# Ten tables instead of eight looked up by one-hot matrix products in a recommendation tower

### What does this kernel compute?

```python
e = jnp.stack([tbl_0[ids[:, 0]], tbl_1[ids[:, 1]], ..., tbl_26[ids[:, 26]]], axis=1)
interactions = jnp.einsum('bnd,bmd->bnm', e, e)
i, j = jnp.triu_indices(27, k=1)
z = interactions[:, i, j]
h = jnp.concatenate([z, dense_ctx], axis=1)       # 2048 x 367
h = jnp.maximum(h @ W_top1 + b_top1, 0.0)         # 367 x 512
h = jnp.maximum(h @ W_top2 + b_top2, 0.0)         # 512 x 256
y = h @ W_top3
```

### What was edited?

- Two features with tables of 1250 rows join the eight of 1000. Their tables are 10 chunks of 128 rows, so a look-up is 20 matmuls and a comparison covers 10 chunks; 17 features are still gathered.
- The staging buffer of the tables lies in the space that `inter`, `inter_h` and `inter_l` take later, so the clearing of `inter` waits for the last table. W1 is staged in `hid1`, `w2_sb` and `hid2`. The context goes to `inter` by DMA, without a buffer of its own and without ScalarE's copy.
- The ids of the looked-up features come one feature at a time into five buffers instead of two at a time into two.
- One-hots 2 and 3 of a pair are made in the pair before it, and look-ups 2 and 3 come ahead of the first transpose; the order of look-ups, layers and units changes in places.
- The four sets that go to the four row groups of a PSUM bank are 16 samples each in a row (they were every fourth sample), so the copies write inner runs of 16 samples instead of runs over the features.

```diff
-SMALL_ROWS = 1000
-CHUNKS = 8
-SMALL = 8
+TABLE_CHUNKS = [8] * 8 + [10] * 2
+MOST = max(TABLE_CHUNKS)
+SMALL = len(TABLE_CHUNKS)
+CHUNK_AT = [sum(TABLE_CHUNKS[:k]) for k in range(SMALL + 1)]
 LARGE = FEATURES - SMALL
 TURNS = (LARGE + 3) // 4
-SMALL_TURNS = SMALL // 2
-TURN_ORDER = ["S0", "A0", "S2", "A1", "S4", "A2", "S6", "A3", "A4", "B0", "B1", "B2", "B3", "B4"]
-TURN_BANK = dict(zip(TURN_ORDER, [2, 0, 1, 2, 0, 1, 2, 0, 1, 2, 0, 1, 0, 1]))
+TURN_ORDER = ["S0", "S2", "A0", "A1", "S4", "A2", "S6", "A3", "S8", "A4", "B0", "B1", "B2", "B3", "B4"]
+TURN_BANK = dict(zip(TURN_ORDER, [2, 0, 1, 2, 0, 1, 2, 0, 1, 2, 0, 2, 1, 0, 1]))
 PAIR_TURNS = len(TURN_ORDER)
 A_TURNS = TURN_ORDER.index("A4") + 1
 STAGES = 4
+IDS = 5
...
-        ctx_sb = sb("ctx_sb", [P, WIDE])
-        ids_wide = sb("ids_wide", [P, 2, 2, WIDE], int32)
-        stage = sb("stage", [P, STAGES, CHUNKS * DIM])
+        ids_wide = sb("ids_wide", [P, IDS, WIDE], int32)
         sides = sb("sides", [P, 2, SLOT])
-        row_int = sb("row_int", [P, CHUNKS], int32)
-        table_h = sb("table_h", [P, SMALL, CHUNKS, DIM], fp32r)
-        table_l = sb("table_l", [P, SMALL, CHUNKS, DIM], fp32r)
-        onehot = sb("onehot", [P, 2, CHUNKS, WIDE], fp32r)
+        row_int = sb("row_int", [P, 8 + 10], int32)
+        table_h = sb("table_h", [P, CHUNK_AT[SMALL], DIM], fp32r)
+        table_l = sb("table_l", [P, CHUNK_AT[SMALL], DIM], fp32r)
+        onehot = sb("onehot", [P, 2, MOST, WIDE], fp32r)
...
+        with nc.sbuf_tensor("stage", [P, STAGES, MOST * DIM], fp32) as stage:
+            pass
+        inter = sb("inter", [P, SLOT, WIDE])
+        inter_h = sb("inter_h", [P, SLOT, WIDE], fp32r)
+        inter_l = sb("inter_l", [P, SLOT, WIDE], fp32r)
...
-                    to = inter[QUAD * q:QUAD * q + FEATURES, 0:n, u * UNIT:(u + 1) * UNIT]
-                    last = copy(to.rearrange("p m (c b) -> p b c m", b=QUADS)[:, j],
-                                ps_g[u % 2][QUAD * j:QUAD * j + FEATURES, :, q * SLOT:q * SLOT + n])
+                    b = u * UNIT + j * SETS
+                    last = copy(inter[QUAD * q:QUAD * q + FEATURES, 0:n, b:b + SETS],
+                                ps_g[u % 2][QUAD * j:QUAD * j + FEATURES, :, q * SLOT:q * SLOT + n]
+                                .rearrange("p c m -> p m c"))
...
         def stage_w1(j):
-            return stage[:, j // 2, (j % 2) * HID1:(j % 2 + 1) * HID1]
+            at = (hid1, hid1, w2_sb, w2_sb, hid2, hid1, hid1)[j]
+            first = (0, 2, 0, 2, 0, 0, 2)[j]
+            return at[:, first:first + 2, :].rearrange("p c b -> p (c b)")
+
+        def chunks_of(table, k):
+            return table[:, CHUNK_AT[k]:CHUNK_AT[k + 1], :].rearrange("p c d -> p (c d)")
+
+        def staged(k):
+            return stage[:, k % STAGES, 0:TABLE_CHUNKS[k] * DIM]
...
-            def load_ids(d):
-                g, k = divmod(2 * d, SMALL)
-                sp.dma_start(ids_wide[:, d % 2, :, :],
-                             ids_small[k:k + 2, g * WIDE:(g + 1) * WIDE].unsqueeze(0).to_broadcast([P, 2, WIDE])
-                             ).then_inc(ids_wide_in[d % 2], 16)
+            def load_ids(k, g):
+                n = g * SMALL + k
+                if n >= IDS:
+                    sp.wait_ge(onehot_ready, n - IDS + 1)
+                sp.dma_start(ids_wide[:, k % IDS, :],
+                             ids_small[k:k + 1, g * WIDE:(g + 1) * WIDE].to_broadcast([P, WIDE])
+                             ).then_inc(ids_wide_in[k % IDS], 16)
 
             def load_table(n):
-                sp.dma_start(stage[:, n % STAGES, :], small_tables[:, n, :]).then_inc(table_in[n], 16)
+                sp.dma_start(staged(n), small_tables[n]).then_inc(table_in[n], 16)
 
             def load_ctx(g):
-                sp.dma_start(ctx_sb[CTX_AT:P, :], ctx_t[:, g * WIDE:(g + 1) * WIDE]).then_inc(ctx_in, 16)
+                sp.wait_ge(inter_zero, 1)
+                sp.wait_ge(inter_low, (g + 1) * UNITS)
+                sp.dma_start(inter[CTX_AT:P, SLOT - 1, :], ctx_t[:, g * WIDE:(g + 1) * WIDE]).then_inc(ctx_in, 16)
 
             sp.dma_start(ids_sb[:, 0:2 * LARGE], ids[:, 0:2 * LARGE]).then_inc(ids_first, 16)
-            load_ids(0)
+            load_ids(0, 0)
+            load_ids(1, 0)
             load_table(0)
             load_table(1)
-            load_ids(1)
+            for k in range(2, IDS):
+                load_ids(k, 0)
             load_table(2)
             load_table(3)
-            for d in range(2, SMALL_TURNS):
-                sp.wait_ge(onehot_ready, 2 * d - 2)
-                load_ids(d)
-                for n in (2 * d, 2 * d + 1):
-                    sp.wait_ge(table_split, n - STAGES + 1)
-                    load_table(n)
+            for n in range(STAGES, SMALL):
+                if n + 1 < SMALL:
+                    load_ids(n + 1, 0)
+                sp.wait_ge(table_split, n - STAGES + 1)
+                load_table(n)
             sp.dma_start(sides[:, :, :], w1_sides).then_inc(sides_in, 16)
+            for j in range(5):
+                sp.dma_start(stage_w1(j), w1[:, j, :]).then_inc(w1_in[j], 16)
+            load_ids(0, 1)
+            load_ids(1, 1)
+            for j in range(5, SLOT):
+                sp.wait_ge(w1_split, j - 4)
+                sp.dma_start(stage_w1(j), w1[:, j, :]).then_inc(w1_in[j], 16)
             load_ctx(0)
-            for j in range(SLOT):
-                sp.wait_ge(table_split, STAGES + j // 2 + 1)
-                sp.dma_start(stage_w1(j), w1[:, j, :]).then_inc(w1_in[j], 16)
+            sp.wait_ge(w1_split, 4)
             sp.dma_start(b1_sb[:, :], b1).then_inc(weights_in, 16)
             sp.dma_start(w2_sb[:, :, :], w2).then_inc(weights_in, 16)
             sp.dma_start(b2_sb[:, :], b2.to_broadcast([P, HID2])).then_inc(weights_in, 16)
             sp.dma_start(w3_sb[:, :], w3.to_broadcast([P, HID2])).then_inc(weights_in, 16)
             for g in range(1, PAIRS):
-                for d in range(SMALL_TURNS * g, SMALL_TURNS * (g + 1)):
-                    sp.wait_ge(onehot_ready, 2 * d - 2)
-                    load_ids(d)
-                sp.wait_ge(ctx_used, g)
-                load_ctx(g)
+                for k in range(SMALL):
+                    if k == SMALL - 1:
+                        load_ctx(g)
+                    if k >= 2 or g > 1:
...
             def look_up(k, to, g):
                 pe.wait_ge(onehot_ready, g * SMALL + (k + 1))
-                for c in range(CHUNKS):
+                for c in range(TABLE_CHUNKS[k]):
                     for part in (table_h, table_l):
-                        last = nc.tensor.matmul(to, part[:, k, c, :], onehot[:, k % 2, c, :],
+                        last = nc.tensor.matmul(to, part[:, CHUNK_AT[k] + c, :], onehot[:, k % 2, c, :],
                                                 start=(c == 0 and part is table_h),
-                                                stop=(c == CHUNKS - 1 and part is table_l))
+                                                stop=(c == TABLE_CHUNKS[k] - 1 and part is table_l))
...
-                        one = emb[:, u * UNIT + c * QUADS + j, 0:FEATURES]
+                        one = emb[:, u * UNIT + j * SETS + c, 0:FEATURES]
...
             def pair(g, final=False):
                 multiply(2, g - 1)
                 multiply(3, g - 1)
+                look_up_even(2, g)
+                look_up_odd(3, g)
                 transpose(0, 0, g)
-                look_up_even(2, g)
                 layer1(0, g - 1)
-                look_up_odd(3, g)
                 transpose(0, 1, g)
+                look_up_even(4, g)
                 layer1(1, g - 1)
-                look_up_even(4, g)
                 look_up_odd(5, g)
                 layer1(2, g - 1)
                 transpose(0, 2, g)
                 look_up_even(6, g)
+                layer1(3, g - 1)
                 look_up_odd(7, g)
-                layer1(3, g - 1)
                 transpose(0, 3, g)
+                look_up_even(8, g)
+                look_up_odd(9, g)
                 transpose(0, 4, g)
                 layer2(0, g - 1)
+                transpose(1, 0, g)
                 multiply(0, g)
-                transpose(1, 0, g)
                 layer2(1, g - 1)
                 transpose(1, 1, g)
                 multiply(1, g)
...
+                if k == 2:
+                    transpose(0, 0, 0)
+                if 2 <= k < 8:
+                    transpose(0, k // 2, 0)
             transpose(0, 4, 0)
             pe.wait_ge(pads_zero, 1)
+            transpose(1, 0, 0)
...
             def split_high(u, g):
+                if u == 0:
+                    act.wait_ge(ctx_in, 16 * g + 16)
                 act.wait_ge(unit_out_act, g * UNITS + (u + 3))
                 act.wait_ge(unit_out_dve, g * UNITS + (u + 3))
                 nc.scalar.copy(inter_h[:, :, unit_of(u)], inter[:, :, unit_of(u)]).then_inc(inter_high, 1)
...
 
             def high_table(n):
```

(120 more changed lines are left out.)

### What does the profiler show before the change?

How to read it: one execution, slowest core, us unless ns; L and a number is a source line. 1 busy time by engine, 2 the same in 40 slices (tenths; PEclk the granted TensorE clock), 3 DMA queues, 4 the chain that set the end, 5 groups by cost and what they waited for, 6 DMA issues and landing times.

```text
span 423.8 us, 13953 instructions
## 1 busy us (share of the span) xinstructions
PE 320.2 (76%) x6000; PEld 299.5 (71%) x6000; DVE 283.0 (67%) x418; ACT 206.7 (49%) x456; POOL 293.1 (69%) x311
## 2 busy tenths in 40 slices
PE   0665675799839994799839994699839994699456
PEld 0665663798739983798729984698729983799355
DVE  4796586766595776766596776767596776763641
ACT  1243756225661477235671476234761477235741
POOL 6777777777777777777777777777777777774000
PEclk9997966699979999699979999699979999699869
DMA  8959732344224532343124322245223532221000
GB/s 162 269 190 312 110 76 56 79 88 93 54 53 86 97 74 56 77 83 97 50 56 86 98 73 55 72 88 97 55 51 86 98 72 59 71 65 39 4 2 2
DMA packets 22151, 35.92 MB, mean 85 GB/s; under 512 B 6384, under 2 KB 15216, under 8 KB 22128
## 3 DMA queue, kind: packets, MB, share of 16 engines
q0 software_dynamic: 9728, 19.94, 17.9%
q1 hardware_dynamic: 12256, 15.51, 17.9%
q10 hardware_dynamic: 144, 0.14, 0.1%
HBM read 35.55 MB, written 0.01 MB: 84 GB/s over the span
## 4 chain that ended last, share of the span: by engine, by line
PE 52%; DVE 26%; issue 9%; ACT 7%; DMA 5%; SPq 1%; ACTq 0%; DVEq 0%
PE ps_t L225 24%; DVE inter L135 16%; PE ps_h L264 13%; PE ps_g L250 7%; DVE onehot L458 6%; PE ps_h L272 4%; PE ps_t L240 3%; ACT inter L135 3%; DMA ids_wide<-ids_small 3%; DMA stage<-small_tables 2%; ACT inter_h L360 2%; ACT emb L349 2%; DVE w_sb L472 1%; DVE table_l L467 1%; DVE hid L487 1%
## 5 line engine op out<-in xcount | busy, mean ns | idle before, releaser
L210 POOL DMA_INDIRECT rows<-tbl,ids_sb x304 | 292.3, 962 | 93.9 <-issue 89.9
L225 PE MATMUL ps_t<-onehot,table_h 128*128 128x256 f32 x512 | 143.3, 313 | 70.0 <-DVE onehot L458 52.4
L458 DVE TENSOR_TENSOR onehot<-ids_wide,ps_rows 128x2048 fp32r<-128x2048 int32 x64 | 144.9, 2285 | 52.1 <-PE ps_t L225 41.4
L225 PEld LDWEIGHTS ps_t<-onehot,table_h 128*128 128x128 f32 x512 | 110.5, 216 | 73.0 <-DVE onehot L458 42.4
L225 PE MATMUL ps_t<-onehot,table_l 128*128 128x256 f32 x512 | 139.9, 306 | 0.0
L225 PEld LDWEIGHTS ps_t<-onehot,table_l 128*128 128x128 f32 x512 | 110.9, 217 | 0.0
L135 ACT COPY inter<-ps_g 27x112 f32<-27x112 f32 (+1 forms) x256 | 90.6, 354 | 41.7 <-PE ps_g L250 38.6
L135 DVE COPY inter<-ps_g 27x112 f32<-27x112 f32 (+1 forms) x256 | 89.8, 351 | 31.1 <-PE ps_g L250 27.8
L250 PE MATMUL ps_g<-emb 128*27 128x27 f32 x4096 | 54.8, 196 | 20.2 <-issue 8.7
L250 PEld LDWEIGHTS ps_g<-emb 128*27 128x27 f32 x4096 | 46.3, 107 | 32.0 <-issue 27.1
L342 ACT COPY emb<-ps_t 128x512 f32<-128x512 f32 x32 | 27.0, 845 | 70.6 <-PE ps_t L225 70.4
(11 more groups left out here) (20 smaller groups left out, 84.9 us busy)
## 6 DMA issues: line engine op xcount, KB each, us to landing
ids_wide<-ids_small SPq DMA_DIRECT2D x32, 256.0 KB, 5.2
rows<-tbl,ids_sb POOLq DMA_INDIRECT x304, 2.6
stage<-small_tables SPq DMA_DIRECT2D x8, 512.0 KB, 8.9
stage<-w SPq DMA_DIRECT2D x7, 256.0 KB, 6.7
w_sb<-w SPq DMA_DIRECT2D x1, 512.0 KB, 4.2
ctx_sb<-dense_ctx SPq DMA_DIRECT2D x8, 32.0 KB
ids_sb<-ids ACTq DMA_DIRECT2D x1, 133.0 KB, 2.3
b_sb<-b SPq DMA_DIRECT2D x1, 128.0 KB, 4.2
```

The source lines that it names most:

```text
L210: nc.gpsimd.indirect_dma_start(rows[:, s, i, :], None, large_tables[i], bass.IndirectOffsetOnAxis(ap=ids_sb[:, t * LARGE + i:t * LARGE + i ...
L225: last = nc.tensor.matmul(to, part[:, k, c, :], onehot[:, k % 2, c, :], start=(c == 0 and part is table_h), stop=(c == CHUNKS - 1 and part ...
L458: nc.vector.tensor_tensor(onehot[:, k % 2, :, :], ids_wide[:, (k // 2) % 2, k % 2, :].unsqueeze(1).to_broadcast([P, CHUNKS, WIDE]), ps_row ...
```

### How long did it take before?

| | |
|---|---|
| median of 3 runs | 427.09 us (425.76 to 427.89) |
| the profiled execution's own time | 425.91 us |
| its span | 423.8 us |
| PE, DVE, ACT, POOL busy | 320.2, 283.0, 206.7, 293.1 us |
| mean granted TensorE clock | 0.907 |
| chain that ended last | PE 52%, DVE 26%, issue 9%, ACT 7%, DMA 5% |
| unit copies, 27x112 | ACT 256 x 354 ns, DVE 256 x 351 ns |

### What was expected?

Two loops, GpSimd's gathers and the TensorE, VectorE and ScalarE pair at 47.6 us, were level and both had to shorten. Start 72 + 6 x 45.6 + 45 + tail 23 = 413.6 us, stated as 414, range 401 to 425.

### What happened to the run time?

The edit saved 3.8% of the run time.

The changed kernel takes 409.64 us (407.96 to 413.25), the kernel before 426.42 us in the same comparison: a ratio of 0.9618, 95% interval 0.9538 to 0.9698, so 3.8% faster. The profiled execution spans 406.5 us against 423.8 us.

The account below looks back on a forecast made before the run.

Parts of the forecast that it names:

- the loop of TensorE and VectorE: TensorE, VectorE and ScalarE repeat a pair of tiles every 47.6 us, about the time of the 38 gathers of a pair.
- 4.4 us of look-ups: TensorE, per pair: 40 look-up matmuls at 0.12 us, less 4 transposes, add about 4.4 us.
- its wait and the half pace: TensorE's 7.32 us wait for a one-hot and 1.4 us of half-pace matmuls should mostly be filled by earlier one-hots.
- this term: Interaction copies: inner runs of 16 save about 0.3 us of a 3.06 us unit, 1 us per pair.
- VectorE's longer way round: VectorE's stretch of copies, score, comparisons and subtraction against TensorE's way round: about 46.5 us per pair, 45.6 with runs of 16.
- the pieces named for it: VectorE's stretch: unit copies 3 us, score 0.9, comparisons 4.6, subtraction 0.6, given for the 46.5 us.
- the first unit 2: Start of the kernel: unit 2 starts near 72 us instead of 67.
- the tail: Stretch behind the last unit 2 start at 400.32 us: stays at 23.5 us, say 23.
- the four terms given for the start: VectorE's start: table splits 3 us, wide comparisons 5.7, early two 4.6, less 6.3 us of waiting on second ids.
- The first two terms: VectorE's start: two table splits add 3 us and two wide comparisons 5.7 us.

### Why the kernel became faster, and where the prediction was right and wrong

The main cause: TensorE no longer stands still behind the last two units of a pair. Before, it waited 7.3 us there for VectorE's one-hot (the one-hot matrix that the next look-up multiplies with its table) and then ran that look-up at half pace, with a granted clock of 0.50. After, the one-hots for look-ups 2 and 3 lie ready, TensorE works through (5.9 of 6.1 us busy), its clock is granted in full (1.00) and a pair takes 44.0 instead of 47.7 us, with two look-ups more: TensorE's idle time in a pair fell from 9.0 to 2.0 us, while its work grew by 3.3 us. The full gain needs three parts of the change together:

- The early one-hots and the order around them. With them alone undone, the changed kernel took 454.4 instead of 409.6 us: 51.1 us per pair. They were not tried alone on the kernel before.
- The inner runs of 16 in the copies of the interactions. With them alone undone the changed kernel took 427.8 us, at 47.7 us per pair. On the kernel before, the runs of 16 alone brought it to 417.5 us, about half of the gain.
- The 32 gathers fewer. Alone they bring nothing: the kernel before with 34 instead of 38 gathers per pair took 424.9 us, 0.999 of its time. But with all the rest of the change and 38 gathers per pair, the kernel took 418.6 us, TensorE waiting 53.4 us for rows. They are the last 9 us. Without them the early one-hots bring nothing on top of the runs of 16 either (418.6 against 417.5 us): in both kernels the last gather starts only at 389.2 and 386.8 us, and some 29 us lie behind it.

The undone parts cost 45, 18 and 9 us, far more than the 17 us gained, so these prices do not add up. One reason is that the two tables themselves cost time: with eight tables and 34 gathers (two features not gathered anew) the changed kernel took 386.1 us. The new staging of the tables, the ids one at a time and the context by DMA stand in every run of the changed kernel and were not undone by themselves.

Point by point:

- The prediction said that the loop of TensorE and VectorE takes 47.6 us per pair, that the gathers stand level with it, and that both must get shorter for a gain. The first half holds. The last clause, that both must get shorter, is wrong: the runs of 16 alone gained 8 us with all 38 gathers in place. An equal rate does not mean that the gathers hold the loop. They had a lead over their use, and the loop ran at 46.6 us per pair (five pairs in 233.1 us) against 47.5 us of gathers and was stopped by rows only in the last pair (waits of 2.1 and 3.2 us).
- It said that TensorE gets 4.4 us of look-ups, but that its wait and the half pace are mostly filled. Right: the wait of 7.3 us is gone, and with ten tables the loop needs 44.0 us per pair, 4.9 us more than with eight (39.1 us in one pair of the kernel with eight tables and 34 gathers, where rows did not hold it). The Trainium skill, "TensorE: Matmul & The Clock Gate", section "What's actually happening", says that the throttled clock is the default state and that activity releases it. The traces agree: of the two levels, 1.2 and 2.4 GHz, the lower is granted after the wait (0.50 over the 16 matmuls of the look-up), where a matmul takes 0.21 instead of 0.12 us, and with the wait filled the granted clock stays at 1.00 in the steady pairs.
- It said that runs of 16 save about 0.3 us of a unit that took VectorE 3.06 us. The direction was right and this term was mis-sized; no row stood behind the 0.3 us. A unit takes 2.19 us, 0.87 us less, on VectorE, and a copy of 112 numbers 265 instead of 359 ns. Both engines gain. For the pair the term was 1 us; with the old copies put back alone a pair took 47.7 instead of 44.0 us, 3.7 us more. Of these, 2.2 us are a wait of TensorE for the copied units, and about 1.5 us, an estimate, the half clock that followed it for 3 us. The Trainium skill, "SBUF — State Buffer", section "Door 1: The DMA port swizzle", states that SBUF serves lines of 16 bytes and that each access to a new line pays a penalty. That fits the side that is written: a copy is 94 ns shorter on VectorE now that its neighbouring numbers lie 4 bytes apart, where they lay 1,024 bytes apart. On the PSUM side the new copies read with a step of 128 bytes and are faster all the same. Which of the two sides, or the number of inner rows (16 before, 7 now), makes the difference was not separated.
- It said that VectorE's longer way round takes 46.5 us per pair, and 45.6 us with the faster copies. The 46.5 us did not follow from the pieces named for it (unit copies, a score, two comparisons and a subtraction, 9.1 us together), and it was too low: with the old copies put back a pair took 47.7 us. A steady pair takes 44.0 us because the copies saved 3.7 and not 1 us. So two errors, 1.2 us one way and 2.7 us the other, partly cancel, and that the sum came out so near is in part luck. VectorE is on the chain there, as forecast: it goes without a gap from unit 1 over the comparisons to units 2 and 3.
- It said that the first unit 2 starts near 72 us, 5 later than before, and that the tail behind the last one takes 23 us. Measured: 71.80 and 22.4 us. But the four terms given for the start (3, 5.7 and 4.6 us more, 6.3 us less) add up to 7 us later, so to 74; that the 72 us came out so near is luck. The first two terms hold, for with eight tables and 34 gathers the changed kernel's first unit 2 starts 8.7 us earlier, at 63.10 us; everything else in the start gave 3.9 us back, where 4.6 and 6.3 us leave 1.7.
- Not forecast: the first period is 50.1 us instead of 44.0. TensorE's multiplies wait 2.3 and 2.8 us there for nothing that the profile names, with the DMA engines 99% busy just before, and its clock is at half for nine microseconds. The kernel before has one such wait at its first unit 2, of 1.7 us. What TensorE waits for there stays open.

The sum came out near (414 forecast, 409.6 measured) because five of the seven periods were 1.6 us shorter than forecast, the last one 2.7 us shorter and the first one 4.5 us longer: 71.8 + 312.3 + 22.4 = 406.5 us of span.

### What carries over to other kernels?

Where two engines feed each other in a loop, look for the point at which one stands idle because the other is still busy with the end of the round, and make its next input one round earlier; undone alone, this cost 45 us here, more than any other part. A producer in the background (here the gathers) that has a lead can be slower than the loop for a while. Compare both its rate and its lead with the loop, since taking work from it gives nothing until the loop has caught up with it. Undo the parts of a change one by one: parts that gain nothing alone may be needed by all the others.

### What did the runs show of the hardware?

- A copy of 27 x 112 fp32 from PSUM to SBUF takes 359 ns on VectorE and 363 ns on ScalarE when it writes 16 inner runs of 7 numbers 1,024 bytes apart, and 265 and 246 ns when it writes 7 inner runs of 16 neighbouring numbers. ScalarE gains more than VectorE.
- One indirect gather follows the other after 1.25 us almost everywhere in the steady part of the kernel, before the change, after it, and with the two tables gathered again, while the other engines' load differs; in the first 40 us, while tables come in, gaps of up to 2.5 us occur; a comparison of 2048 numbers takes 2.29 us, one of 2560 numbers 2.82 us.
- Two waits of TensorE, of 5.9 and 7.3 us, were each followed by 16 look-up matmuls at half pace (0.21 us, granted clock 0.50). A wait of 2.2 us, in the changed kernel with the old copies, was followed by one microsecond at full clock and then 3 us at 0.50. A wait of 1.05 us was not followed by a lower clock.
